# Expert tiles in straight code, products block by block, and weights sent ahead of the records

**Profile.** How to read it: one execution, slowest core, us unless ns; L and a number is a source line. 1 busy time by engine, 2 the same in 40 slices (tenths; PEclk the granted TensorE clock), 3 DMA queues, 4 the chain that set the end, 5 groups by cost and what they waited for, 6 DMA issues and landing times.

```text
span 1106.0 us, 23639 instructions
## 1 busy us (share of the span) xinstructions
PE 870.4 (79%) x8106; PEld 658.2 (60%) x8107; DVE 517.2 (47%) x2113; ACT 559.7 (51%) x746; POOL 507.8 (46%) x649
## 2 busy tenths in 40 slices
PE   3898979869889896988950466898989899987870
PEld 1566656656565675656730244776867687775770
DVE  6728446254462734627322025645546646563440
ACT  6575647446465663745610117447357547555240
POOL 5415236233353522624133723457467568663451
PEclk9899989879999998998975678999989999998995
DMA  4120301202103040120110363145145145333123
GB/s 104 43 84 2 108 5 31 84 1 73 40 21 94 1 112 1 32 83 2 31 29 1 73 169 97 19 120 128 25 122 130 28 119 129 84 73 59 11 25 92
DMA packets 91095, 68.76 MB, mean 62 GB/s; under 512 B 42893, under 2 KB 83275, under 8 KB 89035
## 3 DMA queue, kind: packets, MB, share of 16 engines
q1 hardware_dynamic: 74010, 55.10, 17.2%
q0 software_dynamic: 16912, 11.35, 7.6%
HBM read 46.86 MB, written 21.37 MB: 62 GB/s over the span
## 4 chain that ended last, share of the span: by engine, by line
PE 57%; issue 12%; POOL 8%; DVE 7%; ACT 5%; another core or an unknown queue 3%; DMA 3%; SPq 3%; DVEq 0%; ACTq 0%; POOLq 0%
PE ring L1581 11%; PE pv L1437 8%; PE pv L1608 8%; PE ring L1400 4%; PE ring L1548 3%; PE ring L1404 3%; PE ring L1562 3%; DVE masked L1038 3%; PE ring L1359 2%; PE ring L1448 2%; ACT Pb L843 2%; PE ring L1379 2%; PE ring L1388 2%; PE ring L1328 2%
## 5 line engine op out<-in xcount | busy, mean ns | idle before, releaser
L1240 DVE SCALAR_TENSOR_TENSOR stack<-stack 128x512 f32<-128x512 f32 x240 | 157.8, 691 | 140.6 <-PE pv L1608 60.7
L742 POOL DMA_INDIRECT acc_d<-stack,srec x84 | 167.3, 1992 | 113.8 <-DVE stack L1229 77.8
L913 ACT ACTIVATE stack<-ring,kprm 128x512 f32<-128x512 f32 x160 | 111.0, 793 | 143.5 <-DVE stack L1240 143.1
L1038 DVE CUSTOM_DVE_ANT_0 masked<-ring,mask_max 128x192 bf16<-128x192 f32 (+1 forms) x512 | 141.7, 337 | 76.7 <-PE ring L1359 55.2
L1437 PE MATMUL pv<-Pb,vaug 128*16 128x128 f32 (+3 forms) x2816 | 141.8, 328 | 21.1 <-issue 19.1
L1608 PE MATMUL pv<-stack 128*128 128x128 f32 x1120 | 139.3, 289 | 16.9 <-issue 14.1
L685 POOL TENSOR_SCALAR_AFFINE_SELECT Pb<-Pb 128x1024 f32<-128x1024 f32 x64 | 69.0, 1091 | 178.6 <-ACT Pb L843 178.6
L1608 PEld LDWEIGHTS pv<-stack 128*128 128x128 f32 x1120 | 136.2, 203 | 20.8 <-issue 16.7
L849 ACT ACTIVATE Pb<-ring 128x768 f32<-128x768 f32 x128 | 101.3, 812 | 62.6 <-PE ring L1388 58.2
L1581 PE MATMUL ring<-stack 128*128 128x256 f32 x560 | 125.4, 385 | 1.8 <-issue 1.2
L1437 PEld LDWEIGHTS pv<-Pb,vaug 128*16 128x16 f32 x2816 | 79.3, 98 | 73.9 <-issue 54.9
(11 more groups left out here) (211 smaller groups left out, 1226.6 us busy)
## 6 DMA issues: line engine op xcount, KB each, us to landing
stack<-L_ffn_kan_sl_W SPq DMA_DIRECT2D x20, 1024.0 KB
stack<-hl_d SPq DMA_DIRECT2D x24, 256.0 KB
Pb<-L_ffn_mlp_W SPq DMA_DIRECT2D x22, 256.0 KB
stack<-hl_d SPq DMA_DIRECT2D x24, 128.0 KB
hl_d<-hi SPq DMA_DIRECT2D x7, 384.0 KB, 2.7
hl_d<-lo SPq DMA_DIRECT2D x7, 384.0 KB, 3.3
xb<-L_attn_x SPq DMA_DIRECT2D x9, 256.0 KB
acc_d<-res SPq DMA_DIRECT2D x8, 256.0 KB, 2.4
```

The source lines that it names most:

```text
L742: pool.indirect_dma_start(acc_d, bass.IndirectOffsetOnAxis(ap=srec[:, kind, u % RECS, q, 0:1], axis=0), src[:, u % 2, q, :], None, compute ...
L913: act.activation(sig[z][:, g % SIGS, :], src, ACT.Sigmoid, bias=bias, scale=scale).then_inc(k_sig[z], 1)
L1038: red = dve.tensor_tensor_reduce(masked[:, (NT * n + c) % SLOTS, hh, k0:WQ], slot(job)[:, hh // 2, WQ * (hh % 2) + k0:WQ * (hh % 2 + 1)], ...
L1240: dve.scalar_tensor_tensor(basis[z][:, g % G, :], s_, -1.0, s_, ALU.add, ALU.mult).then_inc(k_bas[z], 1)
```

**Old kernel.**

- median of three runs: 1110.51 us
- the profiled execution, time / span: 1107.8 us / 1106.0 us
- TensorE matmul, busy: 870.4 us (79%)
- VectorE, ScalarE, POOL, busy: 517.2, 559.7, 507.8 us
- granted TensorE clock, mean: 0.901
- TensorE in 565 to 651 us: 25.21 us busy of 86
- TensorE in 790 to 1106 us: 252.82 us busy of 316

**Reference program.**

```python
x = x + attn(layernorm(x))          # attn(x) itself returns x + out
  h = rmsnorm(x, norm_w); q, k, v = h @ Wq, h @ Wk, h @ Wv
  lin = causal_linear_attention(taylor(q @ Wqf), taylor(k @ Wkf), v)   # y / (z + eps)
  win = softmax(q k^T / sqrt(8), window of 64) @ v
  out = concat(lin, win) @ Wout
x = x + ffn(layernorm(x))
  w_full = top-2 of softmax(x @ gate_W), renormalised
  mlp (4 experts): gelu(x @ W1 + b1) @ W2 + b2                          # 128 -> 512 -> 128
  kan (4 experts): basis(ln(basis(ln(x)) @ W0 + b0)) @ W1 + b1          # 128*8 -> 256, 256*8 -> 128
     basis(h) = 1 - tanh((h - grid) * 0.5)^2 on 8 grid points
  out = sum over experts of w_full * expert_out
```

**Patch.** The code for expert tiles is unrolled twelve-fold in place of four-fold. A product goes block by block, each block over all basis functions, with blocks 3 and 2 skipped where a tile has fewer; the completion signal comes once at the end of the product in place of once per basis function. The second KAN product has 16 basis buffers; space for them comes from `y_sb`, the buffer of gelu's tile and `vaug`. In attention two groups of heads go into the same PSUM bank, through a `vaug` with 32 columns a head of which 16 are zero, so that one copy and one transposition serve both. SyncE sends the weights of the first MLP and KAN tile before it waits for the scattered records, and the counts no longer wait for these. `load_first` moves to the end of the turn before. POOL gathers at the head of its turn. Orders on VectorE, ScalarE and TensorE follow.

```diff
-ENTRIES = TILES + 4
+UNROLL = 12
+TURNS = -(-TILES // UNROLL)
+ENTRIES = UNROLL * TURNS + 4
...
-        vaug = sb("vaug", [P, 2, NT, H, 16])
+        vaug = sb("vaug", [P, 2, NT, H // 2, 48])
...
-        basis = [space[2 + z].rearrange("p (r n) -> p r n", r=G) for z in range(2)]
+        basis = [[space[2][:, TS * g:TS * (g + 1)] for g in range(G)],
+                 [space[3][:, TS * g:TS * (g + 1)] for g in range(G)]
+                 + [space[7][:, TS * (4 + g):TS * (5 + g)] for g in range(4)]
+                 + [vaug[:].rearrange("p u t a c -> p (u t a c)")[:, TS * (4 + g):TS * (5 + g)] for g in range(2)]
+                 + [y_sb[:, g, :] for g in range(2)]]
...
+        def head(n, j):
+
+            return 2 * HG * (n % NHG // 2) + 2 * j + n % 2
...
-            for kind in range(2):
-                with sp.If(n_kind[kind] > 0):
-                    load_records(kind, 0, 0, True)
             with sp.If(n_kind[0] > 0):
                 load_mlp(0, 0)
-                load_records(0, 0, 0, False)
-            for kind, u in ((0, 1), (1, 1), (0, 2), (0, 3), (1, 2)):
+            with sp.If(n_kind[1] > 0):
+                load_first(0, 0)
+            sp.wait_ge(slots_stored, SLOTS_LEAD + 128 * B)
+            for kind, u in ((0, 0), (1, 0), (0, 1), (1, 1), (0, 2), (0, 3), (1, 2)):
                 with sp.If(n_kind[kind] > u):
                     load_records(kind, 0, u, True)
-            with sp.Fori(0, TILES // RECS) as i:
-                with sp.If(i * RECS < n_kind[2]):
-                    for u in range(RECS):
-                        k = i * RECS + u
+            with sp.If(n_kind[0] > 0):
+                load_records(0, 0, 0, False)
+            with sp.Fori(0, TURNS) as i:
+                with sp.If(i * UNROLL < n_kind[2]):
+                    for u in range(UNROLL):
+                        k = i * UNROLL + u
                         with sp.If(k < n_kind[1]):
-                            load_first(i, u)
+                            load_records(1, i, u, False)
...
                         with sp.If(k < n_kind[1]):
                             load_second(i, u)
+                        with sp.If(k + 1 < n_kind[1]):
+                            load_first(i, u + 1)
...
+                        with pool.If(k + 3 < n_kind[1]):
+                            gather(1, i, u + 3)
                         with pool.If(k + 1 < n_kind[1]):
                             hidden_coefficients(i, u + 1)
                         with pool.If(k + 1 < n_kind[0]):
                             scatter_add(0, i, u + 1)
-                        with pool.If(k + 3 < n_kind[1]):
-                            gather(1, i, u + 3)
+                        with pool.If(k + 4 < n_kind[0]):
+                            gather(0, i, u + 4)
...
-                    if s == "pv" and n % 2 == 0:
+                    if s == "pv" and n % 4 == 1:
                         dve.wait_ge(pv_done, batch_no(b, 8, LEAD + n + 1))
-                        dve.tensor_copy(y_sb[:, (n // 2) % 2, 0, :], pv[:, 0, :]).then_inc(y_out[0], 1)
+                        dve.tensor_copy(y_sb[:, 0, :], pv[:, 0, :]).then_inc(y_out[0], 1)
...
-            dve.wait_ge(slots_stored, SLOTS_LEAD + 128 * B)
             dve.sem_inc(table_ready, 1)
...
-                    dve.wait_ge(k_mm[z], tile_no(k, STEPS[z], g + 1 - G))
+                    if g == 0:
+                        dve.wait_ge(k_mm[z], tile_no(k, back=1))
...
                         with dve.If(k < n_kind[1]):
-                            basis_functions(1, i, u, range(0, G))
+                            basis_functions(1, i, u)
                         with dve.If(k + 1 < n_kind[1]):
                             hidden_stats(i, u + 1)
-                        with dve.If(k < n_kind[1]):
-                            basis_functions(1, i, u, range(G, G + 2))
-                        with dve.If(k + 1 < n_kind[1]):
                             hidden_norm(i, u + 1)
...
-                                    mm = pe.matmul(pv[32 * j:32 * j + 16, n % 2, q0:q0 + w],
-                                                   vaug[:, p, c, HG * (n % NHG) + j, :], src[:, j, :],
-                                                   start=(c == 0 and x_ == 0), stop=(c == NT - 1),
+                                    mm = pe.matmul(pv[32 * j:32 * (j + 1), n // 2 % 2, q0:q0 + w],
+                                                   vaug[:, p, c, head(n, j) // 2, 16 * (n % 2):16 * (n % 2) + 32],
+                                                   src[:, j, :], start=(n % 2 == 0 and c == 0 and x_ == 0), stop=(c == NT - 1),
...
-                with pe.If(blocks < 3):
+                with pe.If(blocks > 3):
+                    products(3)
+                with pe.If(blocks > 2):
                     products(2)
-                with pe.If(blocks > 2):
-                    with pe.If(blocks < 4):
-                        products(3)
-                    with pe.If(blocks > 3):
-                        products(4)
+                products(0)
+                products(1).then_inc(done, 1)
...
-                def products(n):
+                def products(q):
                     for g in range(2 * G):
                         pe.wait_ge(k_bas[1], tile_no(k, 2 * G, g + 1))
-                        for q in range(n):
-                            mm = pe.matmul(pv[:, 1, P * q:P * (q + 1)], basis[1][:, g % G, P * q:P * (q + 1)],
-                                           kw[u % 2][:, 2048 + D * g:2048 + D * (g + 1)], start=False, stop=True,
-                                           skip_group_check=True)
-                        mm.then_inc(k_mm[1], 1)
+                        mm = pe.matmul(pv[:, 1, P * q:P * (q + 1)], basis[1][g][:, P * q:P * (q + 1)],
+                                       kw[u % 2][:, 2048 + D * g:2048 + D * (g + 1)], start=False, stop=True,
+                                       skip_group_check=True)
+                    return mm
...
+                        with pe.If(k + 2 < n_kind[1]):
+                            rows_transposed(1, i, u + 2)
                         with pe.If(k + 1 < n_kind[1]):
                             kan_first(i, u + 1)
-                        with pe.If(k + 2 < n_kind[1]):
-                            rows_transposed(1, i, u + 2)
```

More of the change, by code:

```diff
@@ L78, in batch_steps @@
               "P": iter([("pv", n, 0, u) for n in range(2 * NHG)]),
-              "Y": iter([("ytr", n, 0, u) for n in range(3)])}
+              "Y": iter([("ytr", 0, 0, u)])}
     steps = [("begin", 0, 0, u)]
@@ L90, in batch_steps @@
     return steps
-TAIL = [("ytr", 3)] + [(step, 0) for step in (
+TAIL = [("ytr", 1)] + [(step, 0) for step in (
     "ycT", "out", "coef2", "h2norm", "store", "h2T", "logit", "choose", "gapexp", "rank", "total", "weights",
@@ L355, in use_no @@
         def use_no(buffers, i, u, per):
-            return i * (RECS // buffers * per) + (u // buffers + 1) * per
+            return i * (UNROLL // buffers * per) + (u // buffers + 1) * per
         W_DMAS = 6
@@ L764, in _ @@
                     gather(kind, 0, u)
+            with pool.If(n_kind[1] > 2):
+                gather(1, 0, 2)
+            with pool.If(n_kind[1] > 0):
+                hidden_coefficients(0, 0)
             with pool.If(n_kind[0] > 0):
                 scatter_add(0, 0, 0)
[L767 to L771, removed]
-                end_of_add(0, 0, 0)
[L773 to L776, removed]
+                end_of_add(0, 0, 0)
+            with pool.Fori(0, TURNS) as i:
+                with pool.If(i * UNROLL < n_kind[2]):
+                    for u in range(UNROLL):
+                        k = i * UNROLL + u
+                        with pool.If(k + 3 < n_kind[1]):
+                            gather(1, i, u + 3)
                         with pool.If(k + 1 < n_kind[1]):
@@ L894, in hidden, with sigmoids @@
                                    bias=mprm[:, u % RECS, f:f + 1]).then_inc(m_g, 1)
-            def sigmoids(z, i, u):
-                k = i * RECS + u
+            def sigmoids(z, i, u, steps):
+                k = i * UNROLL + u
                 if z == 0:
@@ L903, in sigmoids @@
                     act.wait_ge(k_hT, tile_no(k))
-                for g in range(STEPS[z]):
+                for g in steps:
                     f = g // G
@@ L919, in _ @@
                 with act.If(n_kind[1] > u):
[L920 to L924, removed]
+                    sigmoids(0, 0, u, range(G))
+            with act.Fori(0, TURNS) as i:
+                with act.If(i * UNROLL < n_kind[2]):
+                    for u in range(UNROLL):
+                        k = i * UNROLL + u
                         with act.If(k + 1 < n_kind[0]):
@@ L927, in _ @@
                         with act.If(k < n_kind[1]):
-                            sigmoids(1, i, u)
+                            sigmoids(1, i, u, range(2 * G))
                         with act.If(k + 2 < n_kind[1]):
-                            sigmoids(0, i, u + 2)
```

(29 more changed lines are left out.)

165 lines of the change are left out of this document (79 added, 86 removed).

**After the run.** Run time went down by 4.6%.

The changed kernel takes 1058.62 us (median of 9 runs, 1054.52 to 1063.62) where the kernel before takes 1109.41 us beside it (10 runs): ratio 0.9544, 95% interval 0.9521 to 0.9566, or 50.8 us less. The profiled execution of the changed kernel took 1058.61 us, with a span of 1056.8 us, 49.2 us less than before.

What follows compares the result with a forecast made beforehand. The prediction took TensorE to set the pace in both phases, waiting between them for SyncE's queue. Savings of 18 (turnover), 37 (expert turns) and 10 us (attention) sum to 65 us, giving 1045 us, range 1010 to 1080.

Steps and rivals of the forecast that it cites:

- the turnover term: Between attention and expert tiles: sending first weights while records travel saves 18 us, not all of the 45.
- The forecast for the turns: Expert turns: sixteen basis buffers and one path with forward skips save 4 us per full turn, 37 us with loop's returns.
- The sign read for the turns: Expert turns: second products of 128 matmuls took 17.48 and 14.65 us, read as TensorE partly keeping step with sigmoids.
- The forecast of 10 us: Attention: halving the transpositions of y saves about 2 us a batch, 10 us in all with partial overlap.
- a wait of 9.7 us for the second MLP tile: Turnover: the next MLP tile costs TensorE another 9.7 us of waiting, named beside SyncE's late weights.
- hardly adds: Expert turns: POOL's gathers at the head of its turn avoid a stall but add hardly any gain.
- The way to end slower: Expert turns: block-by-block products wait for the whole first-block basis, 7 us in ten turns, about 1115 us; slower 0.04.

**Why the prediction was right, and which term was mis-sized.**

The forecast was 1045 us, within 1010 to 1080, from three savings: 18 us at the turnover (the stretch between attention and the expert tiles), 37 in the expert turns, 10 in attention. The time is 1058.6 us, 50.8 us less than before instead of 65. The direction and the three places of the gain held; the turnover term was too large, and two of the signs from which the terms were read meant something else.

**Main cause: the scheme of the KAN and MLP products.** With the old scheme alone put back into the changed kernel (functions first, three copies of code, ring of 8 basis buffers, VectorE's old order) the kernel took 1089.87 us, by its ratio 36.6 us more, out of the 50.8. The ratio of each run is to the kernel before, timed beside it. The traces say where the time went. A turn works on one KAN and one MLP tile. The eight turns from the second KAN tile to the tenth took 328.4 us before and take 299.6; with the old scheme back they took 323.1, so it accounts for 23.6 of the 28.8 us. TensorE's busy time in them fell from 289.4 to 279.3 us for the same matmuls, at a mean granted clock of 0.97 where it had 0.94, and its idle time from 39.0 to 20.3 us.

The scheme has two parts. With 16 buffers kept and only loop order and copies put back, the kernel took 1073.19 us, by its ratio 21.4 us more, while its trace is 15.0 us longer. TensorE then waited 21.2 us ahead of products with no other engine to wait for, as with 2.4 us ahead of a tile of four blocks, where it jumps over two copies of the code. In the eight turns most of that was no loss: issue waits of 15.5 us replaced 11.8 us of waits for VectorE and ScalarE, and the turns took only 5.4 us longer. Another 10.3 us came from the start of the last KAN tile on. The ring of 8 and the orders that belong to it make the rest, 15 us by ratio, and 18.1 us in the eight turns. ScalarE stood idle ahead of the second product's sigmoids for 143.5 us in all before and for 0.1 us with 16 buffers. Through which wait of TensorE this lengthens a turn is open in part: against the run with 16 buffers and three copies, TensorE was idle 9.7 us more in the eight turns, its waits for the gelu of the next tile were 6.8 us longer, and it was busy 8.4 us more at a mean granted clock of 0.94 where it had 0.96.

The forecast for the turns was 4 us each for nine turns. Eight turns gave 3.6 each. The 5.2 us of these that the old scheme does not take back may come from the twelve-fold code: before, TensorE waited 2.57 and 8.80 us at the head of the second and third round of the four-fold loop; with three copies in twelve-fold code it waited 0 and 2.33 us there. No run put the four-fold code back. The 6.8 us that the traces show beyond the eight turns all lie behind the issue of the last copy, which was not foreseen: from there to the end of the span took 16.6 us before and takes 9.8. With them the gain is 35.6 us where 37 were forecast, and that closeness is luck.

**The sign read for the turns was the clock.** The forecast took a second product of 17.48 us beside another of 14.65 us, with 128 matmuls each, as TensorE keeping step with sigmoids. TensorE had no gap in either: it was busy 17.47 of the 17.48 us, and over all these products its waits for VectorE's basis functions come to 2.8 us. Up to about 830 us it had its lower clock, 1.2 GHz (0.50 of full speed), then the upper one, 2.4 GHz; the product of 14.65 us had 1.00 throughout. Ahead of the slow product, TensorE had been busy 2.77 us of 5.48 us, and idle in the last 2.71 us. From the busy table of the kernel before (stretch, length, PE, PEld, DVE, ACT, POOL, clock, DMA share, GB/s):

```profile
823.48:826.00 2.52, 2.52 (x12) 2.52 (x13) 0.42 (x1) 0.00 (x0) 0.27 (x2) 0.50 0.03 7
830.00:834.00 4.00, 4.00 (x39) 4.00 (x38) 4.00 (x10) 1.92 (x3) 2.35 (x1) 1.00 0.25 68
```

**The code path, named.** The Trainium skill's page "Runtime: NRT & Kernel Launch", section "Instruction fetch mechanics", says that instructions are refilled in 16 KiB blocks and that a taken branch whose target lies outside the current two-page window has to fetch the target page by DMA before it goes on. This case agrees in the size and the place: instruction queue q8 moved 1.80 MB in 110 packets before, 16.4 KB each; with three copies in the changed kernel it moved 104, and in the changed kernel 77; and the waits stand where two copies are jumped over. That the waits are fetches is not shown: with three copies, a packet of q8 also falls into the 3 us ahead of the products of two and three blocks, which did not wait.

**Attention: right.** Half of the transpositions of y went, 256 to 128, and their busy time fell from 35.1 to 18.8 us, 2.0 us a sequence as forecast. The forecast of 10 us met 8.9 us between the traces and 11.3 us with that part put back alone. That run put the copies out of PSUM back too, so the two are not told apart.

**The turnover: the mis-sized term.** The forecast took 18 us because weights and biases had landed 45 us after the records. From the last scatter of records to the first KAN product the changed kernel does take 19.7 us less, and TensorE's wait of 9.0 us for the biases is gone. But the second product of the first MLP tile and a transposition were moved behind that product (4.6 us), the KAN product took 28.8 us where it had taken 16.0, and the turn it opens lasted 47.8 us where it had lasted 32.8, so that 4.7 us were left at the next tile. The step that failed was to end the sum at the first product: its start came forward into a stretch in which TensorE issues single matmuls 1.4 to 2.8 us apart, from 630 to 641 us. With SyncE's old order alone put back the kernel took 1064.13 us, by its ratio 10.7 us more, but that overstates the term: with TensorE's and POOL's new orders kept, the next tile then starts 101.5 us after the scatter, later than the 95.5 us of the kernel before.

The forecast also named a wait of 9.7 us for the second MLP tile, beside SyncE's late weights. The trace shows TensorE half through that MLP product and ScalarE's gelu late, behind sigmoids; TensorE goes on when the first gelu is done:

```profile
675.37 1.26 ACT L893 ACTIVATE Pb<-ring,mprm 128x512 f32<-128x512 f32 x2
676.11 3.62 PE L1548 MATMUL ring<-Pb 128*128 128x512 f32 x4 [9.70 <-issue]
```

In the changed kernel the waits around that MLP product are 3.20 and 1.57 us, and with SyncE's old order put back they stay at 3.19 and 2.01 us. So SyncE's order is not what shortened them.

**POOL's order "hardly adds": right for the pair of moves.** With POOL's old order alone the time rose by 47.4 us, nearly the whole gain, because TensorE had been moved to transpose the KAN rows ahead of the first product and waited 50.8 us for late gathers. With both orders put back together the kernel took 1047.36 us, a ratio of 0.9509 against 0.9544 with overlapping intervals: nothing lost, and perhaps some us gained. The gather at the head pays only for the new place of the transposition.

**The way to end slower did not come.** Products block by block were to wait for the whole basis in their first block, 7 us a turn. In the changed kernel TensorE's waits of the second product for basis functions add up to under 2 us from 640 to 1030 us: with 16 buffers ScalarE and VectorE make nearly all of the basis ahead of that product.

**The parts do not simply add.** Put back one by one, the products, the turnover and attention cost 36.6, 10.7 and 11.3 us, 58.6 in all where 50.8 were gained. The turnover's figure is some 6 us too large, as said, and each figure is uncertain by 4 to 7 us.

What holds the turns now: a stretch of 39 us with 286 matmuls has TensorE busy throughout, while one with 158 matmuls has only 32.03 us of TensorE, and five of the eight turns last 38.8 to 40.8 us. POOL's chain of gather, coefficients, scatter-add and landing is then what the chain of waits goes through. That was read from the trace; no run took POOL's work away.

**What to carry to other kernels.**

Put a conditional piece of code where the common case falls through, and let the rare case skip little: ahead of products behind a jump over two large copies TensorE stood idle for 2.4 to 3 us each time here, and it shows in a profile as "issue" ahead of the first instruction behind the jump. Price such waits by putting the code back, not by adding them up: 15.5 us of them made eight turns only 5.4 us longer, because other waits shrank. Before calling a long product a wait, look at the granted clock beside it. A ring of buffers shorter than one product ties the producer to the consumer; look at what else the producer has to do afterwards, here the gelu of the next tile. When one part of a change is put back and the time leaps, put its partner back too before giving it the credit: 47 us became none.

**What was not expected of the hardware.**

**Slow steps beside POOL's back-to-back gathers.** In the changed kernel POOL issues indirect gathers from 601.35 to 636.39 us almost without a gap. The first 34 matmuls of the first KAN product ran without a gap from 619.70 to 629.45 us, amid these gathers; then single matmuls came 1.4 to 2.8 us apart from 630 to 641 us. The kernel before has the same in its own turnover: four transpositions that elsewhere take 0.60 us together started 2.8 us apart, and SyncE's steps took about 0.70 us each from 616 to 641 us where they had taken 0.24 to 0.48:

```profile
629.01 0.27 PE L1519 MATMUL ring<-identf,y_sb 128*128 128x128 f32 x1 [1.60 <-issue]
...
637.41 0.37 PE L1519 MATMUL ring<-identf,y_sb 128*128 128x128 f32 x1 [2.43 <-issue]
```

With SyncE's old order put back the gathers ended at 629 us, the first KAN product started at 640.66 us, and it took 16.23 us without a gap. It is a coincidence in time in all three traces, and no run took the gathers away, so whether they delay the loading of instructions or something else does stays open.

**The end of the program waited for more than the last copy.** The output copy of the kernel before was done by about 1096 us, yet the span ran to 1106.0 with bursts of 8 GB/s over 2 us, 16 KB each, the size of one instruction block. The changed kernel's span ends 9.8 us after the copy is issued, where it took 16.6; that is the whole 6.8 us gained from the first KAN product of tile 9 to the end. With three copies of the products in twelve-fold code it took 12.4 and 12.5 us. What the end waits for is not shown.

**POOL's first scatter-add of a turn takes 6.1 us, most others 1.5 to 1.9.** In the changed kernel the one of this kind at 883.09 us starts right in VectorE's run of a copy and eight basis functions (882.18 to 887.67 us) and ends at 889.20 us, 1.5 us behind that run. The same was seen at 817.18 us with POOL's old order (6.09 us, ending 1.5 us behind VectorE's run) and at 1039.15 us before (4.89 us, 1.5 us behind). A scatter-add beside no such run takes 1.55 us, so it looks as if it began only when VectorE was done. That VectorE's run holds it up was not tried.
